# Root mean square of the feed-forward's inner values: squares on ScalarE and one-column sums in place of Gram diagonals

## The diff under test

The Gram products of the fp16 high part with both parts, and VectorE's masked reductions of their diagonals, are gone. ScalarE squares each tile of `hid` in place, after the low part has been taken from it. TensorE then sums over the hidden dimension with fp32 matmuls, the squared values as weights and a column of 1/1024 as the moving operand, 32 a sample, into 4 columns of one bank. VectorE adds the scaled epsilon in one small instruction.

```diff
+            pool.memset(one_col[:, 3:4], 1.0 / HID)
...
+            def square(f, m):
+
+                act.wait_ge(lo_ok, f * NH + m + 1)
+                act.activation(hid[:, m], hid[:, m], ACT.Square).then_inc(sq_ok, 1)
...
                     if m >= 1:
                         high(f, m - 1)
+                    if m >= 2:
+                        square(f, m - 2)
                     if m == QSUM_AT and b is not None:
                         query_ms(b)
                     if m == WIDEN_AT and b is not None:
                         query_widen(b)
                 high(f, NH - 1)
+                for m in range(NH - 2, NH):
+                    square(f, m)
                 if following is not None:
                     modulate1(following)
...
             def hidden_squares(f):
 
-                for t in range(NT):
-                    if t % 2 == 0:
-                        dve.wait_ge(gram_ps, f * 2 + t // 2 + 1)
-                    gram = ring[t // 2][:, (t % 2) * 2 * P:(t % 2 + 1) * 2 * P]
-                    ins = dve.tensor_tensor_reduce(
-                        out=gram, in0=gram,
-                        in1=pick[:, :, :].rearrange("p k c -> p (k c)"), scale=1.0,
-                        scalar=now_f[:, 2 * NC + 2:2 * NC + 3], op0=ALU.mult, op1=ALU.add,
-                        accum_out=hid_ms[:, t:t + 1])
-                ins.then_inc(hms_ok, 1)
+                dve.wait_ge(sums_ps, f + 1)
+                dve.tensor_scalar(hid_ms[:, :], ring[0][:, 0:NT], now_f[:, 2 * NC + 2:2 * NC + 3], None,
+                                  ALU.add).then_inc(hms_ok, 1)
...
-            def square_sums(n):
-
-                for t in (2 * n, 2 * n + 1):
+            def square_sums(f):
+
+                for t in range(NT):
                     for m in range(NH):
-                        mm = pe.matmul(ring[n][:, (t % 2) * 2 * P:(t % 2 + 1) * 2 * P], hid_hl[:, m, t, 0],
-                                       hid_hl[:, m, t].rearrange("p k c -> p (k c)"),
+                        if t == 0 and m in (0, NH - 2, NH - 1):
+                            pe.wait_ge(sq_ok, f * NH + max(m + 1, NH - 2))
+                        mm = pe.matmul(ring[0][:, t:t + 1], hid[:, m, t * P:(t + 1) * P], one_col[:, 3:4],
                                        start=(m == 0), stop=(m == NH - 1))
-                mm.then_inc(gram_ps, 1)
+                mm.then_inc(sums_ps, 1)
...
                 down(f, (0, 1))
                 pe.wait_ge(q_scaled, b * NC + NC)
                 ln_turn1(b + 1)
-                square_sums(0)
-                square_sums(1)
+                square_sums(f)
                 down(f, (2, 3))
```

More of the change, by code:

```diff
@@ L69, in adaln_attention_ffn_kernel @@
         cols_f = sb("cols_f", [P, B, 2 * NC + 3])
-        one_col = sb("one_col", [P, 3])
+        one_col = sb("one_col", [P, 4])
         tick = sb("tick", [1, 2])
@@ L147, in adaln_attention_ffn_kernel @@
             "p (m t k c) -> p m t k c", m=NH, t=NT, k=2)
-        pick = sb("pick", [P, 2, P])
         late = wraw[:, :].rearrange("p (n s) -> p n s", s=S)
@@ L204, in adaln_attention_ffn_kernel @@
         gate_ps, up_ps, silu_ok, hid_ok = sem("gate_ps"), sem("up_ps"), sem("silu_ok"), sem("hid_ok")
-        hi_ok, lo_ok = sem("hi_ok"), sem("lo_ok")
+        hi_ok, lo_ok, sq_ok = sem("hi_ok"), sem("lo_ok"), sem("sq_ok")
         h2_last = sem("h2_last")
-        gram_ps, hms_ok, hrs_ok = sem("gram_ps"), sem("hms_ok"), sem("hrs_ok")
+        sums_ps, hms_ok, hrs_ok = sem("sums_ps"), sem("hms_ok"), sem("hrs_ok")
         down_ps, f_scaled, out_ok, last_out = sem("down_ps"), sem("f_scaled"), sem("out_ok"), sem("last_out")
@@ L624, in _ @@
             dve.tensor_copy(ident16[:, :], ident[:, :])
-            for k in range(2):
-                dve.tensor_scalar(pick[:, k], ident[:, :], (1.0 + k) / HID, None, ALU.mult)
             dve.wait_ge(cT_ps, 1)
@@ L1257, in _ @@
             output_projection(B - 1)
-            square_sums(0)
-            square_sums(1)
+            square_sums(B - 2)
             down(B - 2, (2, 3))
@@ L1268, in _ @@
             down(B - 1, (0,))
-            square_sums(0)
-            square_sums(1)
+            square_sums(B - 1)
             down(B - 1, (1, 2, 3))
```

## The computation

```python
x = x + ga * attention(layernorm(x) * (1 + ca) + sa)
h = layernorm(x) * (1 + cb) + sb
gate, up = split(einsum('bsd,hd->bsh', h, ternary(w_gate_up)))
h = silu(gate) * up                                  # (8, 512, 1024)
inv = rsqrt(mean(h * h, axis=-1) + eps)              # one value a token
x = x + gb * einsum('bsh,dh->bsd', h * inv, ternary(w_proj))
```

## Where the time went without the edit

| | |
|---|---|
| time, median of 3 runs | 477.41 us |
| profiled execution: time, span | 478.36 us, 476.4 us |
| TensorE matmul busy | 403.6 us (85%), 2309 instructions |
| TensorE weight load busy | 246.6 us (52%) |
| VectorE busy | 382.7 us (80%) |
| ScalarE busy | 229.7 us (48%) |
| GpSimd busy | 136.5 us (29%) |
| mean granted TensorE clock | 0.939 of 2.4 GHz |
| gate and up matmuls (L1125), 512 | 126.0 us busy, 31.6 us idle before them |
| output projection matmuls (L1108), 128 | 31.0 us busy, 3.9 us idle before them |
| Gram matmuls (L1134), 256 | 29.3 us busy, 0.0 us idle before them |
| down-projection matmuls (L1148), 512 | 60.0 us busy, 0.6 us idle before them |

### Profiler output for the unedited kernel

One profiled execution on the slowest core, in us unless ns is written; L12 is line 12 of the kernel. 1 busy time (PEld: TensorE's weight loads), 2 busy tenths in 40 slices (PEclk: granted clock), 3 DMA queues, 4 the chain that ended last, 5 costly groups with the idle time before them and its releaser, 6 DMA issues.

```text
span 476.4 us, 6895 instructions
## 1 busy us (share of the span) xinstructions
PE 403.6 (85%) x2309; PEld 246.6 (52%) x2309; DVE 382.7 (80%) x806; ACT 229.7 (48%) x367; POOL 136.5 (29%) x178
## 2 busy tenths in 40 slices
PE   2896374886997999889997999799979999799895
PEld 0543252443863477345843485348634684447454
DVE  4899999888879786969686987878696968587664
ACT  2578613655336562745264733555264527460450
POOL 1052634061132504232341414150424133221200
PEclk9797588898998999989998999899998999899999
DMA  8980010000010001000010001000100000000001
GB/s 290 366 279 38 13 76 3 1 0 0 3 44 2 0 1 44 0 0 0 0 44 0 0 0 44 0 0 0 44 0 0 0 26 21 0 0 1 32 14 45
DMA packets 13537, 17.02 MB, mean 36 GB/s; under 512 B 440, under 2 KB 12240, under 8 KB 13264
## 3 DMA queue, kind: packets, MB, share of 16 engines
q1 hardware_dynamic: 13520, 16.80, 10.3%
HBM read 12.59 MB, written 4.21 MB: 35 GB/s over the span
## 4 chain that ended last, share of the span: by engine, by line
issue 33%; PE 15%; POOL 11%; DVE 10%; ACT 1%; POOLq 1%; DVEq 0%
PE ring L1125 7%; PE rows L1148 3%; POOL rstd L315 3%; POOL kv L321 2%; PE ring L1134 2%; PE ring L1108 2%; POOL nt_a L331 1%; DVE ffn_g L787 1%; POOL wraw L342 1%; POOL nt_b L333 1%; POOL nt_a L335 1%; DVE wraw L757 1%; POOL q_rs L337 1%; DVE recur L686 1%; PE rows L1088 1%
## 5 line engine op out<-in xcount | busy, mean ns | idle before, releaser
L1125 PE MATMUL ring<-ffn_in,wguT 128*128 128x512 f16 x512 | 126.0, 400 | 31.6 <-DVE ffn_in L673 19.3
L1125 PEld LDWEIGHTS ring<-ffn_in,wguT 128*128 128x128 bf16 x512 | 49.7, 102 | 101.6 <-issue 14.2
L757 DVE SCALAR_TENSOR_TENSOR wraw<-ring,now_f,wraw 128x512 f32<-128x512 f32 x64 | 47.8, 747 | 23.8 <-PE ring L1125 21.7
L493 ACT ACTIVATE wraw<-ring,now_f 128x512 f32<-128x512 f32 x64 | 43.9, 686 | 47.0 <-PE ring L1125 47.0
L1078 PE MATMUL ring<-h_hi,win_hi 128*128 128x512 f16 x160 | 61.3, 383 | 0.5 <-DVE h_lo L673 0.4
L1078 PE MATMUL ring<-h_lo,win_hi 128*128 128x512 f16 x160 | 61.1, 382 | 0.0
L1078 PE MATMUL ring<-h_hi,win_lo 128*128 128x512 f16 x160 | 61.1, 382 | 0.0
L1148 PE MATMUL rows<-wprojT,hidden_all 128*128 128x256 bf16 x512 | 60.0, 273 | 0.6 <-DVE hidden_all L764 0.6
L1148 PEld LDWEIGHTS rows<-wprojT,hidden_all 128*128 128x128 f16 x512 | 49.3, 98 | 8.8 <-DVE hidden_all L764 3.3
L764 DVE TENSOR_TENSOR hidden_all<-wraw,hidden_all 128x512 f16<-128x512 f32 x64 | 45.2, 706 | 1.5 <-ACT hidden_all L499 0.7
L499 ACT ACTIVATE hidden_all<-wraw 128x512 f16<-128x512 f32 x64 | 40.0, 624 | 13.0 <-DVE wraw L757 13.0
(11 more groups left out here) (172 smaller groups left out, 678.5 us busy)
## 6 DMA issues: line engine op xcount, KB each, us to landing
x_all<-in_L_attn_x_dram SPq DMA_DIRECT2D x8, 512.0 KB, 9.9
out_dram<-x_all SPq DMA_DIRECT2D x7, 512.0 KB, 2.9
wraw<-in_L_ffn_w_gate_up_dram SPq DMA_DIRECT2D x1, 2048.0 KB, 13.9
gates<-gate_rows_dram SPq DMA_DIRECT2D x2, 1024.0 KB, 5.3
ffn_in<-in_L_wmod_dram SPq DMA_DIRECT2D x3, 512.0 KB, 8.3
recur<-in_L_attn_w_in_dram SPq DMA_DIRECT2D x1, 1280.0 KB, 6.1
wraw<-in_L_ffn_w_proj_dram SPq DMA_DIRECT2D x1, 1024.0 KB, 15.8
out_dram<-x_all SPq DMA_DIRECT2D x2, 256.0 KB, 2.5
```

The costliest lines, as they stand in the source:

```text
L493: act.activation(silu_g[:, m % 2], ring[2 * ((m + 1) % 2)][:, :], ACT.Silu, scale=now_f[:, 2 * NC:2 * NC + 1]).then_inc(silu_ok, 1)
L757: dve.scalar_tensor_tensor(hid[:, m], ring[2 * ((m + 1) % 2) + 1][:, :], now_f[:, 2 * NC + 1:2 * NC + 2], silu_g[:, m % 2], ALU.mult, ALU. ...
L1125: mm = pe.matmul(ring[2 * ((m + 1) % 2) + which][:, :], wguT[:, h, at:at + P], r[:, h, :], start=(k == 0), stop=(k == 3))
```

## On the chip

The kernel now needs 14.2% more time.

The kernel after takes 549.53 us, the median of 4 runs (544.28 to 561.27), against 477.34 us before (4 runs). The ratio is 1.1416, with a 95% interval of 1.1356 to 1.1476: slower. By its ratio the kernel after takes about 545 us. That is above the 512 us forecast as the likeliest case, at the upper end of the range of 496 to 546 us, and at the 545 us of the rival in which TensorE's clock falls.

What follows compares the result with a forecast made beforehand. The prediction took TensorE to bound the kernel where the change acts. It summed 477.4 us before, 30 us for the fp32 sums and 5 us for ScalarE's squares to 512 us, range 496 to 546.

Steps and rivals of the forecast that it cites:

- the likeliest case: Whole run: 477.4 us before, plus 30 us for the sums and 5 us for ScalarE's squares, giving 512 us.
- the rival in which TensorE's clock falls: Sums and down-projection: one-column matmuls may drop TensorE to 1.2 GHz, some 4 us a sample, about 545 us; chance 0.35.
- TensorE sets the end in this stage: Gate and up products to next sample's projections: TensorE has no gap; sum cost above 3.50 us reaches the end eight times.
- The price of the fp32 loads: One-column sums: 64 loads at 0.113 us make 7.2 us, at worst 8.8; 3.7 to 5.3 us more a sample.
- The clock: Sums and down-projection: rival has part of them at 1.2 GHz, some 4 us a sample, about 545 us; chance 0.35.
- the nearest row: Query sums before: 8 fp32 matmuls of 8 columns, 16 loads, 2.21 us, counted as 1.8 us, 0.113 us a load.
- ScalarE's squares delaying TensorE by 0.7 us a sample, 5 us in all: Gate and up stage: 8 squares of about 0.6 us fill ScalarE's 0.52 us idle a tile, delaying query-scale widening.
- Nothing counted for VectorE's lighter load: VectorE loses 4 diagonal reductions a sample but was waiting for TensorE there, so no gain was counted.
- Faster outcome by cheap narrow sums: Sums at half the cost per load, at most 3.50 us, plus VectorE savings: about 470 us; faster by over 0.5% 0.04.

## Looking back

### Why the time came out where it did, and which steps of the prediction held

**The main cause.** The kernel became 14.2% slower (ratio 1.1416 with an interval of 1.1356 to 1.1476, about 545 us against 477.34 us) because TensorE, which has no gap in this stage, spends 8.5 to 11.4 us a sample on the one-column sums in place of 3.50 us on the Gram products, and up to 6.2 us in place of 3.5 on the down-projection behind them. Two things make this up. The smaller is the price of the fp32 weight loads at full clock. The larger is that TensorE's granted clock falls from 2.4 to 1.2 GHz while it runs the one-column matmuls, and stays there into the down-projection. With the sums' moving operand widened to 128 columns, the loads unchanged, the clock of this stage stayed at 2.4 GHz in all eight samples, and the ratio was 1.0582. So, by the ratios on 477.34 us, about 28 us of the loss are the loads and about 40 us the clock. The busy times of the two kernels say the same: the sums grow by 29.2 us with the clock held (29.3 to 58.5 us) and by 25.2 more without it (83.7 us), and the down-projection by 16.4 us (60.1 to 76.5 us).

**TensorE sets the end in this stage: right.** The sample's period, from one spread of the query scales to the next, can be counted from TensorE's slots. With the sums in bf16 it is 47.92 us (315.46 to 363.38) with sums of 0.80 and a down-projection of 3.49 us. In the kernel after it is 60.73 us (295.75 to 356.48), with 11.26 and 5.84 us. 47.92 + 10.46 + 2.35 is 60.73: all that TensorE spent more went to the end.

**The price of the fp32 loads: right.** The prediction took 0.113 us a load from the query sums, 7.2 us for 64 loads, 3.7 us a sample more than before. With the clock held at 2.4 GHz and 128 columns the sums took 7.15 us, 3.65 us more than the Gram products. With few columns a load at full clock is a little cheaper: the query sums of the kernel after take 0.106 us a load (280.04 to 281.74 us for 16). In the kernel before they come to the same if one counts from their first matmul (257.20 to 259.10, with 0.4 us of it at the half clock). The prediction counted from the first load, at 256.78, which overlaps an earlier matmul; that its 0.113 us meets the 128-column figure so closely is partly luck. The Trainium skill, in "TensorE: Matmul & The Clock Gate", section "LDWEIGHTS (loading the stationary operand)", puts a load at its columns divided by 1.2, 107 ns for 128; the traces agree for fp32 at full clock, with 106 to 112 ns. In the slow stretch of the kernel after, 36 loads stand in 7.30 us, about twice that.

**The clock: the step that failed.** The prediction's likeliest case let the whole stage run at 2.4 GHz and gave 512 us. It named the fall of the clock as a rival, 0.35 and about 545 us, and that rival is what happened. That its 545 us is also the time by the ratio is partly luck. It took the fall at some 4 us a sample; by the busy times above it cost 41.6 us, 5.2 a sample. A gain that the prediction did not have made up for most of the rest: in the kernel before the clock falls at the wait ahead of the query sums in all six samples that have it, and in the kernel after in none, about 1.4 us a sample and 8.5 us in all. The query sums of the kernel before, the nearest row, could not settle whether one-column sums lose the clock. There the clock rose during fp32 matmuls of 8 columns, but they lasted 2.2 us and had 512-column matmuls on both sides, while the new sums were to last 7 us with nothing between them. The busy share could not warn either: it is 100% in the stretch in which the clock is 0.50. In a row, the one-column sums lost the clock in all eight samples; with 128 columns on the same loads in none; dealt out two at a time among the 256-column matmuls of the down-projection, with the same work, in three of eight, for a ratio of 1.1008. In "TensorE: Matmul & The Clock Gate", section "What's actually happening", the Trainium skill lets the clock follow how busy the array has recently been. By that rule TensorE, which stood still nowhere in this stage, would have kept 2.4 GHz, and the ratio would have been near the 1.0582 of the 128-column run. The trace differs, with 0.50 at 100% busy, and the measurement decides. Why the clock fell under these matmuls stays open: no run changed the type of the loads over a stretch of this length, or tried column counts between 1 and 128.

**ScalarE's squares delaying TensorE by 0.7 us a sample, 5 us in all: the size right, the effect on the time hidden.** With the squares alone added to the kernel before, the ratio was 1.0022 (0.9988 to 1.0056), at most 2.7 us. The idle 0.52 us a tile on ScalarE was not quite enough for them: from the query sums to the Gram products TensorE took 19.70 us in place of 18.89, 0.81 us more, of which it waited 0.35 us for the widened query scales and 0.24 us in the down-projection. The run did not grow by as much because in three of six samples the clock no longer fell at the wait ahead of the query sums.

**Nothing counted for VectorE's lighter load: right as far as the traces show.** No run took VectorE's four reductions away alone. But TensorE's idle time ahead of the gate and up matmuls, where VectorE holds it up, is 31.7 us with them gone and 31.6 us before. The kernel with bf16 sums, which has VectorE's saving too, gained 17.4 us, less than the 21.6 us that its shorter sums free on TensorE.

**Faster outcome by cheap narrow sums: wrong for fp32, right in direction for bf16.** The prediction's way to the other side was that one-column sums cost no more than the Gram's 3.50 us, for 470 us. In fp32 the loads alone exclude it: 64 of them at 0.106 us are 6.8 us. With squares written as bf16 the 32 matmuls took 0.80 us a sample and the run 460.11 us, a ratio of 0.9636 (0.9586 to 0.9685).

### What to carry to other kernels

A sum over partitions by matmul costs the loading of its stationary operand, not its one column: count loads, fp32 as two of 106 to 112 ns a matmul at full clock, and see whether the summed values can be rounded to bf16, where a one-column matmul took 25 ns. Before putting several microseconds of narrow matmuls into a stage that TensorE bounds, ask what the granted clock will do during them and behind them, and price the matmuls that follow at the low clock too. Busy shares do not show this; the granted clock by window does. If narrow fp32 matmuls are needed, dealing them out among wide ones is worth a try: at full clock the two together took 9.3 us in place of 10.6. And when a change leaves a run's time alone, look whether two effects cancel, as the later start of TensorE and the kept clock did with the squares.

### What the runs showed of the hardware

- TensorE's clock fell to 1.2 GHz (granted clock 0.50) in stretches in which it was 100% busy with fp32 loads and one-column matmuls, in all eight samples, and in none with the same loads and 128 columns. With two 256-column matmuls behind every two of the one-column ones it fell in three samples of eight.
- The query sums, fp32 matmuls of 8 columns behind a wait, took 1.70 us at a granted clock of 1.00 and 3.27 us where it was 0.50 throughout (the kernel with 128 columns).
- A one-column matmul with bf16 weights took 25 ns (32 in 0.80 us). With fp32 weights and 128 columns one took 0.22 us at full clock (7.15 us for 32), and with one column 0.35 us where the clock fell inside the stretch (11.26 us for 32). The Trainium skill, in "TensorE: Matmul & The Clock Gate", section "Wait — 56ns, not 53.3ns?", states a floor of about 25 ns from start to start however few the columns; the bf16 sums agree.
